# Three of seven doublings of a rotation table moved from GpSimd to ScalarE and TensorE, and one exponential moved from VectorE to ScalarE

## Chip, cores and metric

One Trainium2 chip; the kernel runs as one program on 8 NeuronCores, each with its own share of the batch, without exchange between them. The metric is the device time of the slowest core in microseconds (us). Engines are named as in the profile: PE (TensorE), DVE (VectorE), ACT (ScalarE), POOL (GpSimd), SP (the engine that issues the DMAs).

## The reference

Three layers follow one another. The first builds, from complex poles, a long convolution kernel of 1024 steps for each of 128 heads and each batch element. The second is a small tower of four blocks in which a complex rotation by a fixed phasor per channel and time step takes part. The third is a base product with gated low-rank experts.

```
dt = exp(log_dt);  A = -exp(inv_A_real) + 1j * A_imag;  dtA = A * dt
Cc = B * C * (exp(dtA) - 1) / A
K  = 2 * real(einsum('chn,hnl->chl', Cc, exp(dtA * l)))        # l = 0..1023, H = 128, N = 64
h  = K + tower(layernorm(K))          # 4 layers: y = silu(layernorm(h)); p = tanh|z| * exp(1j*angle(z))
                                      #   convolution of y with p ** t, t = 0..127, then an MLP 128-512-128
out = h + base_and_lora(layernorm(h)) # h @ W_base.T + b + top-2 of 8 rank-16 experts
```

## The kernel before

Each core works on four sequences. The program has a queue for each engine, written out by hand; an engine runs its queue in order, and semaphores tie the queues together. There is no scheduler.

**Front** (0 to 47.7 us of the profiled span). DVE turns the parameters `par` into `lam` (decay) and `psi` (angle), each of 128 partitions by 128 heads. For this it first computes a polynomial exponential of two rows at once, `ex[:, 0:2]`: row 0 is `a_` = exp(inv_A_real), row 1 is `dt_` = exp(log_dt) (L699 to L706: scaling by 1/ln 2, seven series steps, each waiting for the one ahead of it). `low` (a clamped `lam`, L713) releases ACT, which makes powers `mag_f`, `mag_n`, multiples of the angle `turn_n`, `turn_f`, and then sines and cosines in three groups (`trigonometry`, L534 to L537). DVE reduces each group of angles to fractions of a turn (L695, L748), forms the complex weight `w_re`, `w_im` (L751 to L773) from numerators and a modulus that POOL computes (`nu_re`, `nu_im`, `mod`, L415 to L423, signalled by `s_numer`), and multiplies the tables: `seeded(0)` (L778), the weighted inputs `xw` (L786 to L792), `seeded(1)`, `seeded(2)` (L778).

**Batch loop** (47.7 to about 102 us). For 16 groups of eight heads DVE makes `much_d` and `fine_d` (L298, L301, L808), PE multiplies them (L1145, L1146), ACT copies the result out of PSUM into `kt` (L574) and makes `kblk` and `ksq` (L566, L568). DVE has three buffers: batch i waits for PE's batch i-3 (`s_kp`). PE's batch i waits for ACT's copy of batch i-4 (`s_ev`).

**Rotation tables of the tower.** POOL computes, from the phasors in `vecs`, a unit phasor per channel and layer (`cols`, some 25 operations of 128x4), then seven doublings `rotation(n)`, n = 1, 2, 4 ... 64: entries n+1 to 2n of `cos_t` and `sin_t` (128 x 4 layers x 128 steps) are the first n entries turned by entry n, which takes four operations (L407 to L410). At last it scales both tables into `cos_s` and `sin_s` (L427, L428). The tower reads them first at about 110 us.

**Tower** (about 102 to 182 us) and the **base layer** after it follow; no line of them is touched by the change, apart from the tables that they read.

PE also runs, in the front, column means (L1103, L1109) and the centring of a weight (L1126, L1127), which ACT copies into `winm` (L553) at 42.15 us.

Of the kernel before, what the change touches and what calls it, by code (L numbers as in the profile page):

```python
# [16 lines left out]
P = 128  # L17
# [114 lines left out]
def build_program(nc, x1, x2, params, vecs_in, bin_in, win_t, w1_t, w2_t, b2_in, wout_t, wcat_t, bbase_in,  # L132
                  lora_b, out):
    with ExitStack() as ctx:
        def sem(name):
            return ctx.enter_context(nc.semaphore(name))

        def held(stack, name, shape, dt=F32):
            return stack.enter_context(nc.sbuf_tensor(name, shape, dt))
# [108 lines left out]

        s_const, s_ident, s_dve, s_pool = (sem("s_" + n) for n in ("const", "ident", "dve", "pool"))

        (s_lam, s_turns, s_base, s_mult, s_mag, s_half, s_frac, s_abs, s_trig, s_seed, s_poles, s_numer, s_quot,
         s_one, s_weight, s_xt, s_xw) = (
            sem("k_" + n) for n in ("lam", "turns", "base", "mult", "mag", "half", "frac", "abs", "trig", "seed",
                                    "poles", "numer", "quot", "one", "weight", "xt", "xw"))

        s_dq, s_dvm, s_kp, s_ev, s_evd = (sem("g_" + n) for n in ("dq", "dvm", "kp", "ev", "evd"))

# [84 lines left out]
        def _(pool):  # L342
# [57 lines left out]
            def rotation(n):  # L400

                m = min(n, H - 1 - n)

                def by(part):
                    return part[:, :, n:n + 1].unsqueeze(1).broadcast_to([P, 2, NL, m])
                first = turn_t[:, :, :, 1:1 + m]
                tt(tmp_s[:, 0:2, :, 0:m], first, by(cos_t), ALU.mult)  # L407
                step(tt(tmp_s[:, 2:4, :, 0:m], first, by(sin_t), ALU.mult))
                tt(cos_t[:, :, n + 1:n + 1 + m], tmp_s[:, 0, :, 0:m], tmp_s[:, 3, :, 0:m], ALU.subtract)
                step(tt(sin_t[:, :, n + 1:n + 1 + m], tmp_s[:, 1, :, 0:m], tmp_s[:, 2, :, 0:m], ALU.add))  # L410

            b_ = par[:, A_IM]
            pool.wait_ge(s_poles, 1)
            pool.wait_ge(s_par[1], 16)
            tt(mod, a_, a_, ALU.mult)  # L415
            step(tt(na, b_, b_, ALU.mult))
            tt(mod, mod, na, ALU.add)
            tt(nu_re, par[:, B_IM], b_, ALU.mult)
            tt(nb, par[:, B_RE], a_, ALU.mult)
            tt(nu_im, par[:, B_RE], b_, ALU.mult)  # L420
            step(tt(nc_, par[:, B_IM], a_, ALU.mult))
            tt(nu_re, nu_re, nb, ALU.subtract)
            tt(nu_im, nu_im, nc_, ALU.add).then_inc(s_numer, 1)  # L423
# [75 lines left out]
        def _(act):  # L499
            a = nc.scalar.activation  # L500

            act.wait_ge(s_tab, 1)
            a(cols[:, 6], cols[:, 2], ACT.Tanh).then_inc(s_tanh, 1)

            act.wait_ge(s_lam, 1)
            act.wait_ge(s_const, 2)
# [157 lines left out]
        def _(dve):  # L664
# [11 lines left out]
            def exp_whole(x, rows):  # L676
                return ts(en[:, 0:rows], x, 1.0 / LN2, ROUND, ALU.mult, ALU.add)
# [420 lines left out]
        def _(pe):  # L1098
# [310 lines left out]
```

## Time and profile before

| | |
|---|---|
| median of 3 runs | 250.42 us (250.42 to 250.52) |
| the profiled execution's own time | 250.47 us |
| its span, slowest core (core 1) | 248.7 us; the eight cores 247.6 to 248.7 us |
| busy: PE, DVE, ACT, POOL | 198.9, 210.6, 118.7, 102.3 us |
| mean granted TensorE clock, core 1 | 0.958 |

The time of a run is the slowest core's span with about 1.8 us around it. Busy times are sums over stages with different limits, so each stage is read by itself. A start and a duration are given for each group of instructions; where instructions are issued one behind the other, their durations overlap a little, and the distance from one start to the next is the cost.

### The profile page before, as it was taken

How to read it: one execution, taken by the hardware profiler on the slowest of the kernel's cores; microseconds unless marked ns; L12 is line 12 of the kernel's file. 1: busy time of each engine (PE TensorE's matmuls, PEld its weight loads, DVE VectorE, ACT ScalarE, POOL GpSimd, SP SyncE). 2: the span in 40 equal slices, each digit the busy share in tenths (PEclk: the TensorE clock that was granted, in tenths of full speed). 3: DMA queues.
4: the chain of work that ended last, by engine and by line, in shares of the span. 5: the costliest groups of instructions: out<-in, count | busy, mean ns of one | idle time of the engine just before them, and what ended most of it. 6: DMA issues, size and time to landing. Idle time of an engine off the chain costs nothing.

```text
span 248.7 us, 4331 instructions; the slowest of 8 cores (247.6 to 248.7 us)
## 1 busy us (share of the span) xinstructions
PE 198.9 (80%) x1526; PEld 172.3 (69%) x1526; DVE 210.6 (85%) x525; ACT 118.7 (48%) x282; POOL 102.3 (41%) x147
## 2 busy tenths in 40 slices
PE   0568307088698989966899999997999999999992
PEld 0524107088698989723678787876889989999891
DVE  4999999999999997789999889986597976695762
ACT  2499991016666565633667667774325120300100
POOL 6899993000000000145888788887314040050400
PEclk9979967759999999999999999999999999999999
DMA  5999960000000000000000000000000030201102
GB/s 103 298 331 302 342 220 0 0 3 0 3 3 0 3 0 3 1 0 3 0 1 3 1 0 3 0 1 0 4 0 3 0 84 3 86 0 53 34 0 84
DMA packets 5719, 12.27 MB, mean 49 GB/s; under 512 B 577, under 2 KB 3521, under 8 KB 5186
## 3 DMA queue, kind: packets, MB, share of 16 engines
q1 hardware_dynamic: 5698, 12.00, 15.6%
q8 instruction: 12, 0.20, 0.3%
q14 instruction: 9, 0.07, 0.1%
HBM read 9.90 MB, written 2.10 MB: 48 GB/s over the span
## 4 chain that ended last, share of the span: by engine, by line
PE 50%; DVE 39%; issue 5%; ACT 4%; DMA 1%; DVEq 0%
PE psum L1279 6%; PE psum L1281 6%; PE psum L1280 6%; PE psum L1214 6%; PE psum L1206 6%; DVE much_d L298 5%; DVE fine_d L301 5%; PE psum L1145 3%; PE psum L1146 3%; ACT zb L618 2%; PE psum L1161 2%; PE psum L1211 2%; DVE ex L692 2%; DVE res L829 2%; DVE tab_d L778 2%
## 5 line engine op out<-in xcount | busy, mean ns | idle before, releaser
L1145 PE MATMUL psum<-much_d,fine_d 128*64 128x64 f32 x256 | 33.6, 234 | 13.3 <-DVE much_d L808 13.3
L1145 PEld LDWEIGHTS psum<-much_d,fine_d 128*64 128x64 f32 x256 | 27.0, 147 | 14.5 <-DVE much_d L808 14.1
L1279 PE MATMUL psum<-wbh,xh 128*128 128x324 f32 (+1 forms) x96 | 33.4, 348 | 0.0
L1146 PE MATMUL psum<-much_d,fine_d 128*64 128x64 f32 x256 | 32.9, 232 | 0.0
L574 ACT ACTIVATE kt<-psum 64x256 f32<-64x256 f32 (+1 forms) x32 | 19.0, 594 | 29.2 <-PE psum L1146 29.0
L1281 PE MATMUL psum<-wbh,xl 128*128 128x324 f32 (+1 forms) x96 | 32.5, 338 | 0.0
L1280 PE MATMUL psum<-wbl,xh 128*128 128x324 f32 (+1 forms) x96 | 32.5, 338 | 0.0
L433 POOL TENSOR_TENSOR rsk<-rsk,powers 128x3 f32<-128x3 f32 (+1 forms) x2 | 1.4, 716 | 65.8 <-DVE rsk L822 65.8
L1146 PEld LDWEIGHTS psum<-much_d,fine_d 128*64 128x64 f32 x256 | 27.0, 148 | 0.0
L459 POOL TENSOR_TENSOR wbl<-wraw,wbh 128x580 fp32r<-128x580 f32 x16 | 24.8, 1550 | 0.0
L1109 PE MATMUL psum<-wraw,over_l 128*128 128x512 f32 (+1 forms) x48 | 19.0, 537 | 4.2 <-DMA wraw<-wcat_t 4.2
L606 ACT ACTIVATE hid<-psum,vecs 128x128 f32<-128x128 f32 x64 | 18.2, 367 | 7.5 <-PE psum L1206 7.5
L1206 PE MATMUL psum<-zb,w 128*128 128x128 f32 x128 | 18.4, 287 | 3.4 <-ACT zb L618 3.4
L298 DVE TENSOR_TENSOR much_d<-xw,far_d 128x512 f32<-128x512 f32 x32 | 20.6, 684 | 0.1
L301 DVE TENSOR_TENSOR fine_d<-tab_d 128x512 f32<-128x512 f32 x32 | 20.6, 685 | 0.0
L1206 PEld LDWEIGHTS psum<-zb,w 128*128 128x128 f32 x128 | 15.5, 191 | 6.9 <-ACT zb L618 6.9
L1281 PEld LDWEIGHTS psum<-wbh,xl 128*128 128x128 f32 x96 | 18.0, 188 | 1.4
L1279 PEld LDWEIGHTS psum<-wbh,xh 128*128 128x128 f32 x96 | 18.1, 189 | 1.3
L1280 PEld LDWEIGHTS psum<-wbl,xh 128*128 128x128 f32 x96 | 18.1, 188 | 1.3
L494 POOL TENSOR_TENSOR rso<-rso,powers 128x1 f32<-128x1 f32 x4 | 2.6, 646 | 39.5 <-DVE rso L1034 39.5
L1214 PE MATMUL psum<-w,hid 128*128 128x128 f32 x128 | 18.5, 288 | 0.0
L1214 PEld LDWEIGHTS psum<-w,hid 128*128 128x128 f32 x128 | 15.5, 191 | 1.9
(235 smaller groups left out, 512.9 us busy)
## 6 DMA issues: line engine op xcount, KB each, us to landing
wraw<-wcat_t SPq DMA_DIRECT2D x4, 1160.0 KB, 14.9
w<-w_t SPq DMA_DIRECT2D x2, 1024.0 KB
out<-h SPq DMA_DIRECT2D x8, 162.0 KB, 4.0
out<-h SPq DMA_DIRECT2D x4, 188.0 KB, 2.4
winm<-win_t SPq DMA_DIRECT2D x1, 512.0 KB, 6.7
woraw<-wout_t SPq DMA_DIRECT2D x1, 512.0 KB, 13.8
lbraw<-lora_b SPq DMA_DIRECT2D x1, 512.0 KB, 13.7
bbase<-bbase_in SPq DMA_DIRECT2D x1, 512.0 KB, 14.5
```

Of the source, the lines that this page charges most:

```text
L298: yield tt(dst.rearrange("p h (a c) -> p h a c", c=C), xw[:, part, t, :].unsqueeze(2).broadcast_to(wide_x), far[:, part, :, t].rearrange(" ...
L301: yield tt(dst.rearrange("p h (b a) -> p h b a", a=8), near[:, part, 0, t].unsqueeze(2).broadcast_to(wide_p), near[:, 1 - part, 1, t].unsq ...
L459: tt(wbl[:, k, n], wraw[:, k, n], wbh[:, k, n].bitcast(F32), ALU.subtract).then_inc(w_lo, 1)
L574: ins = a(dst, src, ACT.Copy)
L1109: ins = mm(psum[:, bank, 0:cols_.stop - cols_.start], over_l[:], wraw[:, k, cols_], start=(k == 0), stop=(k == A - 1))
L1145: mm(o, fine_d[:, s % DB, 0, h], much, start=True, stop=False)
L1146: ins = mm(o, fine_d[:, s % DB, 1, h], much, start=False, stop=True)
L1206: mm(psum[:, bank, at:at + H], w1[:, lay, f * P:(f + 1) * P], zb[:, u], start=True, stop=True).then_inc(t_w1, 1)
L1214: ins = mm(psum[:, STREAM[c], 0:D], hid[:, u, f], w2[:, lay, f], start=False, stop=(f == FC - 1), skip_group_check=True)
L1279: mm(dst, xh[:, u, k, :], wbh[:, k, o:o + n], start=(k == 0), stop=False)
L1280: mm(dst, xh[:, u, k, :], wbl[:, k, o:o + n], start=False, stop=False)
L1281: return mm(dst, xl[:, u, k, :], wbh[:, k, o:o + n], start=False, stop=(bank == 4 and k == A - 1))
```

## The change

Five edits belong together.

1. On DVE the front exponential is computed for one row (`log_dt`, 128x128) instead of two (128x256). The other row, `a_` = exp(inv_A_real), is one ACTIVATE on ACT, as are the squares `na` and `mod`. These three stand at the head of ACT's queue; DVE and POOL wait for them by `s_ea`.
2. POOL computes the numerators first, ahead of the phasors (`cols`), with seven operations instead of nine; it waits for the second half of the parameters (`s_par[1]`) instead of `vecs`.
3. POOL does the doublings n = 1, 2, 4, 8 alone. For n = 16, 32, 64 ACT multiplies the first n entries by entry n, in eight ACTIVATEs with a scale per partition (`parts`), PE adds and subtracts the products with an identity and a negated identity (`joined`, four matmuls), and ACT copies the sum from PSUM bank 4 (`joined_out`).
4. The two scalings into `cos_s`, `sin_s` are eight ACTIVATEs on ACT.
5. ACT's `Tanh` moves from the head of its queue to a place between `turn_n` and `mag_n`.

```diff
-NPOW = 7
+ON_POOL = (1, 2, 4, 8)
+ON_TENSOR = (16, 32, 64)
...
+            pool.wait_ge(s_par[1], 16)
+            tt(nu_re, par[:, B_IM], b_, ALU.mult)
+            tt(nu_im, par[:, B_RE], b_, ALU.mult)
+            pool.wait_ge(s_ea, 1)
...
+            tt(mod, mod, na, ALU.add).then_inc(s_numer, 1)
+
             pool.wait_ge(s_vecs, 16)
...
-            for k in range(NPOW):
-                rotation(1 << k)
-            scale = vecs[:, SCL:SCL + NL].unsqueeze(2).broadcast_to([P, NL, H])
-            tt(cos_s[:], cos_t, scale, ALU.mult).then_inc(s_tab, 1)
-            tt(sin_s[:], sin_t, scale, ALU.mult).then_inc(s_tab, 1)
+            for n in ON_POOL:
+                last = rotation(n)
+            last.then_inc(s_low, 1)
...
-            act.wait_ge(s_tab, 1)
-            a(cols[:, 6], cols[:, 2], ACT.Tanh).then_inc(s_tanh, 1)
+            act.wait_ge(s_clamp, 1)
+            a(a_, a_, ACT.Exp).then_inc(s_ea, 1)
+            act.wait_ge(s_par[1], 16)
+            a(na, par[:, A_IM], ACT.Square).then_inc(s_ea, 1)
+            act.wait_ge(s_ea, 2)
+            a(mod, a_, ACT.Square).then_inc(s_ea, 1)
...
+            def parts(i):
+
+                n = ON_TENSOR[i]
+                m = min(n, H - 1 - n)
+                for l in range(NL):
+                    for at, part in ((0, cos_t), (2, sin_t)):
+                        ins = a(tmp_s[:, at:at + 2, l, 0:m], turn_t[:, :, l, 1:1 + m], ACT.Copy,
+                                scale=part[:, l, n:n + 1])
+                ins.then_inc(s_parts, 1)
...
+                if s == 0:
+                    joined_out(1)
+                    parts(2)
+                if s == 1:
+                    joined_out(2)
+                    for tab, scaled in ((cos_t, cos_s), (sin_t, sin_s)):
+                        for l in range(NL):
+                            ins = a(scaled[:, l], tab[:, l], ACT.Copy, scale=vec(SCL + l))
+                        ins.then_inc(s_tab, 1)
...
-            step(ts(ex, par[:, INV_A:INV_A + 2], -87.0, 88.0, ALU.max, ALU.min))
-            step(exp_whole(ex, 2))
+            ts(ex, par[:, INV_A:INV_A + 2], -87.0, 88.0, ALU.max, ALU.min).then_inc(s_clamp, 1)
+            dve.wait_ge(s_clamp, 1)
+            log_dt = ex[:, 1:2]
+            step(exp_whole(log_dt, 1))
...
+            dve.wait_ge(s_ea, 1)
             step(stt(lam, a_, -1.0, dt_, ALU.mult, ALU.mult))
...
+            def joined(i):
+
+                n = ON_TENSOR[i]
+                m = min(n, H - 1 - n)
+                pe.wait_ge(s_parts, i + 1)
+                for at, first, second, matrix in ((0, 0, 3, nident), (256, 1, 2, ident)):
+                    o = psum[:, JOINED, at:at + NL * m]
+                    mm(o, ident[:], tmp_s[:, first, :, 0:m], start=True, stop=False)
+                    ins = mm(o, matrix[:], tmp_s[:, second, :, 0:m], start=False, stop=True)
+                ins.then_inc(s_joined, 1)
...
             for s in range(BATCHES):
                 batch(s)
+                if s < 2:
+                    joined(s + 1)
```

POOL's queue at the place behind its fourth doubling, before the change (the last two of three doublings, `rotation(32)` and `rotation(64)`, the two scalings, and the first operation at the batch loop's end; `rotation(16)` stands ahead of them in the same four lines):

```order
L407 TENSOR_TENSOR tmp_s<-turn_t 128x8x32
L408 TENSOR_TENSOR tmp_s<-turn_t 128x8x32
L409 TENSOR_TENSOR turn_t<-tmp_s 128x4x32
L410 TENSOR_TENSOR turn_t<-tmp_s 128x4x32
L407 TENSOR_TENSOR tmp_s<-turn_t 128x8x63
L408 TENSOR_TENSOR tmp_s<-turn_t 128x8x63
L409 TENSOR_TENSOR turn_t<-tmp_s 128x4x63
L410 TENSOR_TENSOR turn_t<-tmp_s 128x4x63
L427 TENSOR_TENSOR cos_s<-turn_t,vecs 128x512
L428 TENSOR_TENSOR sin_s<-turn_t,vecs 128x512
L433 TENSOR_TENSOR rsk<-rsk,powers 128x3
```

Now the same place: behind `rotation(8)` stands at once the operation of the batch loop's end.

```order
L425 TENSOR_TENSOR tmp_s<-turn_t 128x8x8
L426 TENSOR_TENSOR tmp_s<-turn_t 128x8x8
L427 TENSOR_TENSOR turn_t<-tmp_s 128x4x8
L428 TENSOR_TENSOR turn_t<-tmp_s 128x4x8
L440 TENSOR_TENSOR rsk<-rsk,powers 128x3
```

Fourteen operations are gone from here, and POOL has nothing to do from there to the end of the batch loop.

POOL's queue at its first wait for a DMA, now (`wcol` holds the numerators and the modulus, `cols` the phasors; before, the first row here was the first `cols` row):

```order
L382 TENSOR_TENSOR wcol<-par 128x128
L383 TENSOR_TENSOR wcol<-par 128x128
L385 TENSOR_TENSOR wcol<-par,ex 128x128
L386 TENSOR_TENSOR wcol<-par,ex 128x128
L387 TENSOR_TENSOR wcol<-wcol 128x128
L388 TENSOR_TENSOR wcol<-wcol 128x128
L390 TENSOR_TENSOR wcol<-wcol 128x128
L393 TENSOR_TENSOR cols<-vecs 128x4
L394 TENSOR_TENSOR cols<-vecs 128x4
```

The seven wide operations thus stand ahead of the phasors instead of behind them.

ACT's queue from the copy into `winm` over the first two evictions of the batch loop, now (before, `winm` was followed at once by the `kt` rows):

```order
L574 ACTIVATE tmp_s<-turn_t 128x2x16 x8
L591 ACTIVATE winm<-psum 128x8x128
L583 ACTIVATE turn_t<-psum 128x8x16
L574 ACTIVATE tmp_s<-turn_t 128x2x32 x8
L614 ACTIVATE kt<-psum 64x8x32 x2
L583 ACTIVATE turn_t<-psum 128x8x32
L574 ACTIVATE tmp_s<-turn_t 128x2x63 x8
L614 ACTIVATE kt<-psum 64x8x32 x2
L606 ACTIVATE kblk<-kt 128x32x8
L608 ACTIVATE ksq<-kt 128x32x8
L583 ACTIVATE turn_t<-psum 128x8x63
L625 ACTIVATE cos_s<-turn_t,vecs 128x128 x4
```

Sixteen products, three copies from PSUM and, behind the last row, four more scalings now stand between the evictions of batches 0, 1 and 2.

## Rows read from the trace of the kernel before

**Rows 1.** Busy time by stage, core 1: stage, length, PE, PEld, DVE, ACT, POOL, PEclk, DMA

```profile
32.50:47.60 15.10, 5.22 (x32) 5.06 (x32) 15.02 (x10) 5.92 (x8) 6.80 (x4) 0.74 0.15 57
47.60:102.00 54.40, 46.64 (x609) 44.92 (x610) 50.62 (x86) 29.31 (x62) 0.88 (x1) 0.91 0.01 2
```

**Rows 2.** Timeline of DVE, 26.75 to 50.8 us: start, duration, instruction

```profile
26.75 0.50 DVE L760 SCALAR_TENSOR_TENSOR wcol<-col 128x128 f32<-128x128 f32 x1
...
32.53 2.28 DVE L778 TENSOR_TENSOR tab_d<-tab_d,mag_n 128x2048 f32<-128x2048 f32 x1
34.73 1.20 DVE L786 TENSOR_TENSOR xw<-x1s,wcol 128x512 f32<-128x512 f32 x1
...
40.60 0.69 DVE L792 TENSOR_TENSOR xw<-xw,xt 128x512 f32<-128x512 f32 x1
41.20 4.15 DVE L778 TENSOR_TENSOR far_d<-far_d,mag_f 128x3840 f32<-128x3840 f32 x1
...
47.66 1.29 DVE L298 TENSOR_TENSOR much_d<-xw,far_d 128x512 f32<-128x512 f32 x2
...
50.80 1.28 DVE L298 TENSOR_TENSOR much_d<-xw,far_d 128x512 f32<-128x512 f32 x2
```

**Rows 3.** Timeline of POOL: end of the fourth doubling, and its last operations

```profile
25.87 0.25 POOL L410 TENSOR_TENSOR turn_t<-tmp_s 128x32 f32<-128x32 f32 x1
...
32.53 2.85 POOL L409 TENSOR_TENSOR turn_t<-tmp_s 128x252 f32<-128x252 f32 x1
...
37.92 1.49 POOL L428 TENSOR_TENSOR sin_s<-turn_t,vecs 128x512 f32<-128x512 f32 x1
```

**Rows 4.** Timeline of DVE, 3.29 to 12 us: the exponential, two rows and one row wide

```profile
3.29 0.29 DVE L677 TENSOR_SCALAR ex<-ex 128x256 f32<-128x256 f32 x1
...
8.62 0.29 DVE L708 TENSOR_TENSOR col<-par,ex 128x128 f32<-128x128 f32 x1
...
10.67 0.28 DVE L683 SCALAR_TENSOR_TENSOR ex<-ex,col 128x128 f32<-128x128 f32 x1
10.99 0.23 DVE L722 TENSOR_SCALAR col<-col 128x128 f32<-128x128 f32 x1
...
11.74 0.22 DVE L691 TENSOR_SCALAR ex<-ex 128x128 f32<-128x128 f32 x1
11.99 0.29 DVE L726 TENSOR_TENSOR col<-col 128x128 f32<-128x128 f32 x1
```

**Rows 5.** Timeline of POOL: first and last of its nine operations on `wcol`

```profile
12.09 0.45 POOL L415 TENSOR_TENSOR wcol<-ex 128x128 f32<-128x128 f32 x1
...
15.97 0.50 POOL L423 TENSOR_TENSOR wcol<-wcol 128x128 f32<-128x128 f32 x1
```

**Rows 6.** Groups by form, DVE, 12.1 to 16.7 us: count, busy us, mean ns

```profile
L692 DVE SCALAR_TENSOR_TENSOR ex<-ex 128x128 f32<-128x128 f32 x6 | 3.0, 508 | 0.1
```

**Rows 7.** DMA: issue on SP's timeline; issues with KB each and median us to landing

```profile
1.65 0.42 SPq L321 DMA_DIRECT2D par<-params  x1
...
par<-params SPq DMA_DIRECT2D x1, 192.0 KB, 4.6
```

**Rows 8.** Timeline of ACT, front: start, duration, instruction, idle before and its releaser

```profile
9.55 3.10 ACT L509 ACTIVATE mag_f<-col 128x128 f32<-128x128 f32 x15 [2.11 <-DVE col L713]
...
18.20 1.84 ACT L521 ACTIVATE turn_n<-base_t 128x128 f32<-128x128 f32 x7
...
24.89 0.39 ACT L529 ACTIVATE col<-col,vecs 128x128 f32<-128x128 f32 x1
...
27.17 1.13 ACT L537 ACTIVATE tab_d<-tab_d,vecs 128x1024 f32<-128x1024 f32 x1
...
31.68 1.88 ACT L537 ACTIVATE far_d<-far_d,vecs 128x1920 f32<-128x1920 f32 x1
...
35.46 1.13 ACT L537 ACTIVATE tab_d<-tab_d,vecs 128x1024 f32<-128x1024 f32 x1
```

**Rows 9.** Busy time by stage, start of the loop (columns as in rows 1)

```profile
50.90:56.90 6.00, 5.96 (x56) 5.96 (x57) 5.93 (x10) 1.21 (x2) 0.00 (x0) 0.50 0.01 3
```

More of the change, by code:

```diff
@@ L58 @@
 ROTATED = (0, 1, 6, 7)
+JOINED = 4
 PROJECTED = (4, 5, 3, 7)
@@ L184, in build_program @@
         tmp_s = held(front, "tmp_s", [P, 4, NL, H // 2])
+        nident = held(front, "nident", [P, P])
         seeds = ExitStack()
@@ L249, in build_program @@
         s_const, s_ident, s_dve, s_pool = (sem("s_" + n) for n in ("const", "ident", "dve", "pool"))
-        (s_lam, s_turns, s_base, s_mult, s_mag, s_half, s_frac, s_abs, s_trig, s_seed, s_poles, s_numer, s_quot,
+        (s_lam, s_turns, s_base, s_mult, s_mag, s_half, s_frac, s_abs, s_trig, s_seed, s_numer, s_quot,
          s_one, s_weight, s_xt, s_xw) = (
             sem("k_" + n) for n in ("lam", "turns", "base", "mult", "mag", "half", "frac", "abs", "trig", "seed",
-                                    "poles", "numer", "quot", "one", "weight", "xt", "xw"))
+                                    "numer", "quot", "one", "weight", "xt", "xw"))
         s_dq, s_dvm, s_kp, s_ev, s_evd = (sem("g_" + n) for n in ("dq", "dvm", "kp", "ev", "evd"))
@@ L261, in build_program @@
         s_tab, s_tanh = sem("t_tab"), sem("t_tanh")
+        s_clamp, s_ea, s_low, s_nident, s_parts, s_joined, s_turned = (
+            sem("k_" + n) for n in ("clamp", "ea", "low", "nident", "parts", "joined", "turned"))
         (t_bn, t_mv, t_xn, t_tp, t_s) = ([sem(f"t_{n}{w}") for w in "12"] for n in ("bn", "mv", "xn", "tp", "s"))
@@ L373, in _ @@
             (r2, zero, rad, inv, cr, ci, mag, c1, c2, c3, _, _, ire, iim) = (cols[:, i] for i in range(14))
+            b_ = par[:, A_IM]
+            pool.wait_ge(s_par[1], 16)
+            tt(nu_re, par[:, B_IM], b_, ALU.mult)
+            tt(nu_im, par[:, B_RE], b_, ALU.mult)
+            pool.wait_ge(s_ea, 1)
+            tt(nb, par[:, B_RE], a_, ALU.mult)
+            step(tt(nc_, par[:, B_IM], a_, ALU.mult))
+            tt(nu_re, nu_re, nb, ALU.subtract)
+            tt(nu_im, nu_im, nc_, ALU.add)
+            pool.wait_ge(s_ea, 3)
+            tt(mod, mod, na, ALU.add).then_inc(s_numer, 1)
             pool.wait_ge(s_vecs, 16)
@@ L409, in rotation @@
                 tt(cos_t[:, :, n + 1:n + 1 + m], tmp_s[:, 0, :, 0:m], tmp_s[:, 3, :, 0:m], ALU.subtract)
[L410 to L423, printed above, removed]
-            for k in range(NPOW):
-                rotation(1 << k)
-            scale = vecs[:, SCL:SCL + NL].unsqueeze(2).broadcast_to([P, NL, H])
-            tt(cos_s[:], cos_t, scale, ALU.mult).then_inc(s_tab, 1)
-            tt(sin_s[:], sin_t, scale, ALU.mult).then_inc(s_tab, 1)
+                ins = tt(sin_t[:, :, n + 1:n + 1 + m], tmp_s[:, 1, :, 0:m], tmp_s[:, 2, :, 0:m], ALU.add)
+                if n < ON_POOL[-1]:
+                    step(ins)
+                return ins
+            for n in ON_POOL:
+                last = rotation(n)
+            last.then_inc(s_low, 1)
             def kernel_rstd(i):
@@ L522, in _ @@
             ins.then_inc(s_mult, 1)
+            act.wait_ge(s_tab, 1)
+            a(cols[:, 6], cols[:, 2], ACT.Tanh).then_inc(s_tanh, 1)
             for half in range(2):
@@ L550, in _, with joined_out @@
             a(wsum[:, EARLY_COLUMNS], psum[:, 0, :], ACT.Copy, scale=float(L)).then_inc(w_sums, 1)
+            act.wait_ge(s_ident, 1)
+            a(nident[:], ident[:], ACT.Copy, scale=-1.0).then_inc(s_nident, 1)
+            def parts(i):
[6 more added lines that the diff above has]
+                ins.then_inc(s_parts, 1)
+            def joined_out(i):
+                n = ON_TENSOR[i]
+                m = min(n, H - 1 - n)
+                act.wait_ge(s_joined, i + 1)
+                a(turn_t[:, :, :, n + 1:n + 1 + m],
+                  psum[:, JOINED, :].rearrange("p (x n) -> p x n", x=2)[:, :, 0:NL * m].rearrange(
+                      "p x (l m) -> p x l m", l=NL), ACT.Copy).then_inc(s_turned, 1)
+                act.wait_ge(s_turned, i + 1)
+            act.wait_ge(s_low, 1)
+            parts(0)
             act.wait_ge(s_wcen, 1)
             a(winm[:, :, 0:D], psum[:, 2:4, :].rearrange("p b (k d) -> p (b k) d", d=D), ACT.Copy).then_inc(s_winc, 1)
+            joined_out(0)
+            parts(1)
             def projected(s):
@@ L698, in _ @@
             dve.wait_ge(s_par[0], 16)
-            step(ts(ex, par[:, INV_A:INV_A + 2], -87.0, 88.0, ALU.max, ALU.min))
-            step(exp_whole(ex, 2))
-            step(exp_whole_back(2))
-            step(exp_rest(ex, 2))
-            step(exp_rest_low(2))
+            ts(ex, par[:, INV_A:INV_A + 2], -87.0, 88.0, ALU.max, ALU.min).then_inc(s_clamp, 1)
+            dve.wait_ge(s_clamp, 1)
+            log_dt = ex[:, 1:2]
+            step(exp_whole(log_dt, 1))
+            step(exp_whole_back(1))
+            step(exp_rest(log_dt, 1))
+            step(exp_rest_low(1))
             for i in range(len(EXP_TERMS)):
-                step(exp_series(i, 2))
-            step(stt(ex, eq, 1.0, es, ALU.add, ALU.mult))
+                step(exp_series(i, 1))
+            step(stt(dt_, eq[:, 0], 1.0, es[:, 0], ALU.add, ALU.mult))
             dve.wait_ge(s_par[1], 16)
-            tt(psi, par[:, A_IM], dt_, ALU.mult).then_inc(s_poles, 1)
+            tt(psi, par[:, A_IM], dt_, ALU.mult)
+            dve.wait_ge(s_ea, 1)
             step(stt(lam, a_, -1.0, dt_, ALU.mult, ALU.mult))
@@ L1128, in _ @@
             ins.then_inc(s_wcen, 1)
+            def joined(i):
+                n = ON_TENSOR[i]
+                m = min(n, H - 1 - n)
+                pe.wait_ge(s_parts, i + 1)
[4 more added lines that the diff above has]
+                ins.then_inc(s_joined, 1)
+            pe.wait_ge(s_nident, 1)
+            joined(0)
             def batch(s):
```

## The prediction

> **What bounds the kernel now.** I read the busy times by stage first. From 32.5 to 47.6 us DVE is busy 15.02 of 15.10, and in the batch loop 50.62 of 54.40, while ACT has 29.31 there and POOL next to nothing [rows 1]. So DVE bounds the front and the loop, and the moment at which the loop begins, 47.66 on its timeline [rows 2], decides when all that follows begins. The tower behind the loop is not touched; it starts earlier or later by what the front does.
>
> Then I read DVE's timeline beside POOL's. The six products of 128x512 that form the weighted inputs run from 34.73 to 41.20, though the last of them, at 40.60, takes only 0.60 to the next start [rows 2]. POOL's last operation ends at 39.41, between the two [rows 3]. In the other direction POOL's operation of 128x252 at 32.53 lasts 2.85 us, and DVE's L778 begins at the same 32.53 and hands over at 34.73 [rows 2, 3]. Where both engines are in wide operations on SBUF they take turns. So POOL's doublings, which nobody needs before the tower, cost DVE time on the path.
>
> **Term 1, the exponential one row wide.** With two rows it goes from 3.29 to 8.62, 5.33 us, in four scalings and nine two-input operations that each wait for the one before. One row wide a two-input step costs 0.32 (10.67 to 10.99) and a scaling 0.25 (11.74 to 11.99) [rows 4]. So 9 x 0.32 + 4 x 0.25 = 3.88: 1.45 gained, if POOL is quiet.
>
> **Term 2, POOL's products earlier.** Before, nine of them lay between 12.09 and 16.47, 0.49 each [rows 5], and a DVE step of the same width took 0.51 there instead of 0.28 [rows 4, 6]. Now seven start when the second half of the parameters lands: issued at 1.65, landing 4.6 later, 6.25 [rows 7]. They last 7 x 0.49 = 3.4 us, to 9.7. DVE loses 0.23 per contended step, one step in about 0.55, so 3.4 / 0.55 x 0.23 = 1.4, where it lost 4.4 / 0.55 x 0.23 = 1.8 before: 0.4 gained. But the loss now lies ahead of `lam`, which releases ACT. Undisturbed, ACT would start at 9.55 - 1.45 = 8.1 [rows 8]. If all DVE work from 6.25 to there is slowed by 0.55 / 0.32, 1.85 us becomes 3.2 and ACT starts at 9.4. I take 9.1, nearer to the contended end, since POOL's seven follow one another: 0.45 earlier.
>
> **Term 3, ACT's chain.** It runs without a gap from there to the sines. `Tanh`, now inside it, costs about 0.2 (the small operations at 18.20 take 0.26 each [rows 8]), and a little is lost where the angle from a contended DVE comes late, say 0.1. So all of ACT's ends move up by about 0.15; bounds 0.9 earlier and 0.2 later. The exponential and the two squares lie before 7 us, when ACT waited anyway; they cost nothing, and would cost their length if the parameters came after `lam`.
>
> **Term 4, the weight and the first table.** L760 needs DVE, 26.75 - 1.45 - 0.4 = 24.9, and ACT's half-angle sines, 24.89 + 0.39 - 0.15 = 25.1 [rows 2, 8]. Ten operations of 128x128 from L760 to L778 took 5.78 with POOL in its wide doublings. With POOL quiet they take between 10 x 0.20 = 2.0 (all issued without a wait) and 10 x 0.32 = 3.2; half of them wait, 2.6. That gives 27.7. L778 also needs ACT's first group, 27.17 + 1.13 - 0.15 = 28.15 [rows 8]. So ACT becomes the last to arrive: L778 at 28.2 instead of 32.53, 4.3 gained, terms 1 to 3 included. POOL's fourth doubling ended at 26.12 [rows 3]; should it now end 2 us later, its small operations fall beside L760 to L773, and at 0.23 for each of some four steps cost up to 0.9.
>
> **Term 5, the weighted inputs.** Six operations at 0.60 and a short wait, 3.7, instead of 41.20 - 34.73 = 6.47: 2.75 gained. The next two tables follow at 28.2 + 2.2 + 3.7 = 34.1 and 38.2. ACT delivers their sines at 31.68 + 1.88 - 0.15 = 33.4 and 35.46 + 1.13 - 0.15 = 36.4 [rows 8]: no wait.
>
> **Sum.** 4.3 + 2.75 = 7.05; the loop begins at 40.6.
>
> **What the moved doublings cost where they land.** ACT gets 24 products, 8 scalings, three copies and the negated identity. A small operation costs 0.26 (no pointer) to 0.39 (scale per partition) [rows 8]; at 0.3 the 32 take 9.6. The first eight and the identity fall where ACT waits for PE's centring. Some 8 fall into the loop's head. ACT has 54.40 - 29.31 = 25 us free in the loop [rows 1], half a batch's time in each batch, and DVE does not wait for ACT but for PE, three buffers back. PE's three joins stand between batches. At the head of the loop PE runs at granted clock 0.50, the 1.2 GHz level, and does 56 of its rows in 6.0 us [rows 9], so 3.4 per batch of 32 rows against DVE's 3.14 (47.66 to 50.80) [rows 2]. DVE's batch 5 at 40.6 + 5 x 3.14 = 56.3 is the first that can feel it: it needs PE's batch 2. Batch 0 from 43.8 ends at 47.2; join 1 (four matmuls twice as wide, at most 16 row times of 0.107, 1.7) at 48.9; batch 1 at 52.3; then join 2, which needs ACT's third products: eviction 1.2, copy, 8 x 0.39 after 47.2, so about 52, at most 3.4 long; batch 2. If the clock rises about 6 us after the start as before, join 2 and batch 2 run at half these times and end near 56. So I put this cost at nothing, with 2.8 as its upper bound if the low clock lasted through batch 2 (3.4 + 3.4 after 52.3 is 59.1, against 56.3). Where the loop begins at once behind the centring, the clock may not fall at all.
>
> **The time.** 250.47 - 7.05 = 243.4 us on the profiled execution, which is the runs' median within 0.05 us. A difference under 0.2% (0.5 us) would be no change.
>
> **The rivals.** (a) *POOL's products hold `lam` back by their whole length.* The rows show a DVE step longer by 0.23 beside a POOL operation of 0.49, about half of it [rows 5, 6]. Should each of the five or so steps from 6.25 to `lam` now come behind a POOL operation that has just begun, each loses 0.49 instead of 0.23, and ACT starts 1.2 later than I took, at 10.3. Its first group ends at 29.3, L778 gains 3.15, the sum is 5.9: 244.6. Against it stands the mean of 508 ns over six steps [rows 6]. The Trainium skill, "SBUF — State Buffer", section "Who interferes with whom", speaks for it: a VectorE instruction with two SBUF inputs and a GpSimd instruction that reads SBUF exclude one another for the whole instruction, and whichever is issued second is blocked until the other ends. By that rule the whole 0.49 is lost wherever DVE comes just behind; the trace's 0.23 says that on the mean it comes in the middle.
>
> (b) *The joins hold the loop.* PE late by 1 to 2.8 at batch 5, as worked out: 244.4 to 246.2. For it: the low clock at the head [rows 9]. Against it: DVE's three buffers, and that this PE idle before the loop shrinks.
>
> (c) *DVE's slow stretch is not POOL's doing.* Then terms 4 and 5 stay as they are and only terms 1 and 2 are left, 1.85: 248.6. Against it: the 0.60 right after POOL's last operation.
>
> (d) *Slower.* PE's clock stays at the low level far into the loop. PE is busy 46.64 there at a mean clock of 0.91 [rows 1]; at 0.50 that is 85, or 5.3 per batch with its share of projections, against 3.14. The first five batches carry no projection and lose 3.4 - 3.14, some 0.3 each; from batch 5 on each loses 2.2, and DVE's buffers cover about 0.9. So the gain is eaten when three of the later ones are slow, some 25 us into the loop, and with the low clock through batch 9 the loss is 5 x 0.3 + 5 x 2.2 - 0.9 = 11.6: 255.0. Against it: in the loop before, the low level lasted 6 us, and the mean is 0.91.
>
> **How the numbers follow.** Forecast, gain 6.4 to 8.0 (the low end with POOL's doublings beside the weight, the high end with ACT 0.9 earlier and DVE's own path deciding): 0.72, own range 242.4 to 244.1. (a) 0.13. (b) 0.06. (c) 0.03. (d) 0.03. More gain than 8: 0.03. The range reaches over (a) to 245.0 and down to 242.2. Slower is (d), 0.03; no change is the half of (c) in which terms 1 and 2 are lost beside POOL too, 0.02; the rest is faster, 0.95.
>
> **What the next profile would show.** Term 1: the step to `psi` before 8 us. Term 2: POOL's first products near 6.3 and DVE steps near 0.5 beside them. Term 3: ACT's first powers at 9.1 and the first group's end near 28.1. Term 4: DVE idle a few tenths ahead of the first L778-like operation, at 28.2. Term 5: products at 0.6 each. The loop's first products at 40.6, no idle DVE in it, and everything behind it 7 us earlier. I am wrong if POOL still works beside the weight, if `lam` comes after 9.6, or if DVE waits for PE inside the loop.

## The result, and the profile after

The changed kernel takes 243.62 us, the median of four runs (243.25 to 244.10), where the kernel before, run beside it on the same chip, takes 250.42 (250.37 to 250.52). The ratio is 0.9729, 95% interval 0.9709 to 0.9750: 6.8 us faster. Forecast were 243.4 us and a range of 242.2 to 245.0. Medians here and below leave out three executions of the kernel before, of 269.72 to 271.39 us, in which the cores of one die show a lower granted clock.

The page of the kernel after was taken on its slowest core, core 4, in an execution of 244.1 us. First its head and the busy time of each engine:

```profile
span 242.3 us, 4402 instructions; the slowest of 8 cores (240.8 to 242.3 us)
PE 203.4 (84%) x1550; PEld 176.2 (73%) x1550; DVE 202.5 (84%) x525; ACT 128.9 (53%) x321; POOL 88.1 (36%) x131
```

The stage before the loop and the loop itself, with the columns of [rows 1]:

```profile
32.50:40.60 8.10, 4.33 (x20) 4.37 (x21) 7.99 (x5) 6.17 (x16) 0.00 (x0) 0.50 0.30 105
40.60:95.00 54.40, 50.48 (x648) 47.54 (x646) 50.63 (x88) 38.16 (x90) 0.88 (x1) 0.99 0.01 2
```

The stage that took 15.10 us from 32.50 now ends some 7 us earlier, and POOL does nothing in it. In the loop DVE is as busy as before, 50.63 of 54.40. ACT has 8.85 us more to do, and PE's mean clock is 0.99 where it was 0.91.

DVE's timeline of the kernel after (start, duration, instruction, and in brackets idle time ahead of it with its releaser). L830 is the line that was L778 in [rows 2], L838 to L844 were L786 to L792, and L304 was L298:

```profile
7.62 0.49 DVE L759 TENSOR_TENSOR col<-par,ex 128x128 f32<-128x128 f32 x1
...
24.80 0.39 DVE L812 SCALAR_TENSOR_TENSOR wcol<-col 128x128 f32<-128x128 f32 x1
...
27.35 0.28 DVE L825 TENSOR_TENSOR wcol<-wcol 128x128 f32<-128x128 f32 x1
27.77 2.29 DVE L830 TENSOR_TENSOR tab_d<-tab_d,mag_n 128x2048 f32<-128x2048 f32 x1
29.98 0.68 DVE L838 TENSOR_TENSOR xw<-x1s,wcol 128x512 f32<-128x512 f32 x1
...
33.72 4.15 DVE L830 TENSOR_TENSOR far_d<-far_d,mag_f 128x3840 f32<-128x3840 f32 x1
...
40.18 1.29 DVE L304 TENSOR_TENSOR much_d<-xw,far_d 128x512 f32<-128x512 f32 x2
...
55.85 1.28 DVE L304 TENSOR_TENSOR much_d<-xw,far_d 128x512 f32<-128x512 f32 x2
```

The first table product starts at 27.77 (32.53 before), the six products take 29.98 to 33.72, 3.74 us (6.47 before), and the loop begins at 40.18 on this core (47.66 on the core of [rows 2]; 47.37 on core 4 of before). Batch 5, at 55.85, starts with no idle time ahead of it.

Rows 2 are from core 1, and the cores of the kernel before differ. On core 4 the lines look like this:

```profile
34.98 2.28 DVE L778 TENSOR_TENSOR tab_d<-tab_d,mag_n 128x2048 f32<-128x2048 f32 x1
37.18 0.68 DVE L786 TENSOR_TENSOR xw<-x1s,wcol 128x512 f32<-128x512 f32 x1
```

There the ten operations of the weight, from L760 on, took 7.63 us (27.35 to 34.98), where core 1 has 5.78, and the six products 3.73, where core 1 has 6.47: POOL had ended at 34.91, before the products began. Cores 0, 3, 5 and 6 are like core 4, and core 2 lies between. On core 7 POOL worked on to 45.07, and DVE's last two table products took 4.99 and 3.12 instead of 4.15 and 2.28. All the same the loop began between 47.27 and 47.95 on all eight cores. Which DVE operations POOL lengthens depends on when the two meet; what it costs in all is much the same.

POOL's timeline: its first product and the end of its last doubling. The next thing it does is in the loop.

```profile
5.61 0.46 POOL L382 TENSOR_TENSOR wcol<-par 128x128 f32<-128x128 f32 x1 [2.64 <-DMA par<-params]
...
25.65 0.31 POOL L428 TENSOR_TENSOR turn_t<-tmp_s 128x32 f32<-128x32 f32 x1
93.00 0.88 POOL L440 TENSOR_TENSOR rsk<-rsk,powers 128x3 f32<-128x3 f32 x1 [67.04 <-DVE rsk L874]
```

ACT's timeline: the start of the powers, that of `turn_f` (L529 was L518), `Tanh` in its new place, the end of the first group of half-angle sines, and the second and third sets of small products in the loop:

```profile
9.16 3.10 ACT L520 ACTIVATE mag_f<-col 128x128 f32<-128x128 f32 x15 [2.96 <-DVE col L765]
...
14.52 3.09 ACT L529 ACTIVATE turn_f<-base_t 128x128 f32<-128x128 f32 x15
...
19.18 0.21 ACT L535 ACTIVATE cols<-cols 128x4 f32<-128x4 f32 x1
19.24 3.50 ACT L538 ACTIVATE mag_n<-col 128x128 f32<-128x128 f32 x14
...
26.54 1.13 ACT L550 ACTIVATE tab_d<-tab_d,vecs 128x1024 f32<-128x1024 f32 x1
...
44.02 2.03 ACT L574 ACTIVATE tmp_s<-turn_t 128x64 f32<-128x64 f32 x8
...
47.72 2.44 ACT L574 ACTIVATE tmp_s<-turn_t 128x126 f32<-128x126 f32 x8
```

PE's timeline: the second and third join, which stand between the loop's first batches, and the first pair of batch 2 behind them:

```profile
46.10 0.49 PE L1189 MATMUL psum<-tmp_s,ident 128*128 128x128 f32 x2 [0.50 <-ACT tmp_s L574]
...
50.21 0.69 PE L1189 MATMUL psum<-tmp_s,ident 128*128 128x252 f32 x2 [0.94 <-ACT tmp_s L574]
...
52.11 0.33 PE L1211 MATMUL psum<-much_d,fine_d 128*64 128x64 f32 x2
```

PE waits 0.50 and 0.94 us for ACT's products at the two joins, and DVE's batches go on without a gap. In the loop DVE waits for PE once, 1.84 us at its end (92.24 on this core), and that wait was there before too (1.84 at 99.73 on core 1).

### The profile page after: what moved, and what is told of

Read it like the earlier page. It is cut to its first block, busy times and chain, and to the rows that moved or that the text cites. A ratio compares the mean times of both kernels' runs of the same rounds, so it can differ in the third digit from the quotient of the medians.

```text
span 242.3 us, 4402 instructions; the slowest of 8 cores (240.8 to 242.3 us)
## 1 busy us (share of the span) xinstructions
PE 203.4 (84%) x1550; PEld 176.2 (73%) x1550; DVE 202.5 (84%) x525; ACT 128.9 (53%) x321; POOL 88.1 (36%) x131
## 4 chain that ended last, share of the span: by engine, by line
PE 52%; DVE 28%; ACT 11%; issue 5%; DMA 1%; DVEq 0%
PE psum L1274 7%; PE psum L1282 7%; PE psum L1347 6%; PE psum L1349 6%; PE psum L1348 6%; DVE much_d L304 5%; DVE fine_d L307 5%; PE psum L1211 3%; PE psum L1212 3%; ACT zb L667 3%; PE psum L1227 2%; PE psum L1279 2%; DVE res L881 2%; DVE far_d L830 2%; DVE much_d L860 2%
## 5 line engine op out<-in xcount | busy, mean ns | idle before, releaser
L1211 PE MATMUL psum<-much_d,fine_d 128*64 128x64 f32 x256 | 31.1, 224 | 2.5 <-DVE much_d L860 2.5
L1212 PE MATMUL psum<-much_d,fine_d 128*64 128x64 f32 x256 | 30.5, 222 | 0.0
L1211 PEld LDWEIGHTS psum<-much_d,fine_d 128*64 128x64 f32 x256 | 25.1, 138 | 3.9 <-DVE much_d L860 2.9
L1212 PEld LDWEIGHTS psum<-much_d,fine_d 128*64 128x64 f32 x256 | 25.1, 138 | 0.0
L1161 PE MATMUL psum<-wraw,over_l 128*128 128x512 f32 (+1 forms) x48 | 19.7, 556 | 5.5 <-DMA wraw<-wcat_t 5.5
L1274 PE MATMUL psum<-zb,w 128*128 128x128 f32 x128 | 18.9, 292 | 3.3 <-ACT zb L667 3.1
L1274 PEld LDWEIGHTS psum<-zb,w 128*128 128x128 f32 x128 | 16.0, 196 | 6.9 <-ACT zb L667 6.9
L304 DVE TENSOR_TENSOR much_d<-xw,far_d 128x512 f32<-128x512 f32 x32 | 20.6, 684 | 0.1
L1282 PE MATMUL psum<-w,hid 128*128 128x128 f32 x128 | 19.2, 295 | 0.0
L1282 PEld LDWEIGHTS psum<-w,hid 128*128 128x128 f32 x128 | 16.1, 197 | 1.9
L1161 PEld LDWEIGHTS psum<-wraw,over_l 128*128 128x128 f32 x48 | 8.5, 216 | 12.4 <-DMA wraw<-wcat_t 7.6
```

Source lines behind the costliest of these rows:

```text
L304: yield tt(dst.rearrange("p h (a c) -> p h a c", c=C), xw[:, part, t, :].unsqueeze(2).broadcast_to(wide_x), far[:, part, :, t].rearrange(" ...
L1161: ins = mm(psum[:, bank, 0:cols_.stop - cols_.start], over_l[:], wraw[:, k, cols_], start=(k == 0), stop=(k == A - 1))
L1274: mm(psum[:, bank, at:at + H], w1[:, lay, f * P:(f + 1) * P], zb[:, u], start=True, stop=True).then_inc(t_w1, 1)
L1282: ins = mm(psum[:, STREAM[c], 0:D], hid[:, u, f], w2[:, lay, f], start=False, stop=(f == FC - 1), skip_group_check=True)
```

## The experiments

Seven runs were made in two sets, each set on one chip with the kernel before beside it (medians 250.46 us in the first, 250.27 in the second). A gain read from the ratio differs by some tenths of a us from the difference of the medians; where it does, both are given. The changed kernel itself was run again in the second set.

**One half of the change alone: the wide doublings and the scaling on ACT and PE.** The exponential stays two rows wide on DVE, `Tanh` stands first on ACT, and POOL's products stay behind the phasors.

```
-            a(a_, a_, ACT.Exp).then_inc(s_ea, 1)
...
+            act.wait_ge(s_tab, 1)
+            a(cols[:, 6], cols[:, 2], ACT.Tanh).then_inc(s_tanh, 1)
...
-            ts(ex, par[:, INV_A:INV_A + 2], -87.0, 88.0, ALU.max, ALU.min).then_inc(s_clamp, 1)
...
+            step(ts(ex, par[:, INV_A:INV_A + 2], -87.0, 88.0, ALU.max, ALU.min))
+            step(exp_whole(ex, 2))
```

> Only the doublings and scalings are moved to ACT and PE; the exponential, the numerators and Tanh stay as before. Theory (the gain is DVE freed of POOL's wide operations): the release of ACT stays near 9.5 us, L760's counterpart near 26.7, ten operations then take 2.7 instead of 5.8, so the first table product starts near 29.4, the loop near 41.8, and the time is 244.5 to 245.0. Rival (the shorter exponential and ACT's earlier start carry the gain): the loop stays above 46 and the time above 248.

Measured: 244.82 us (244.60 to 244.93), ratio 0.9762 (0.9742 to 0.9782). DVE's timeline of this kernel, its first table product, the first product of the weighted inputs and the loop's start:

```profile
29.83 2.28 DVE L821 TENSOR_TENSOR tab_d<-tab_d,mag_n 128x2048 f32<-128x2048 f32 x1
32.03 0.69 DVE L829 TENSOR_TENSOR xw<-x1s,wcol 128x512 f32<-128x512 f32 x1
...
42.22 1.29 DVE L304 TENSOR_TENSOR much_d<-xw,far_d 128x512 f32<-128x512 f32 x2
```

The products take 0.69 each. On the mean of the eight cores the loop begins at 41.78, 5.76 us earlier than before (47.54); on this core, 4, at 42.22 instead of 47.37. This half alone brings 5.6 us by the medians (250.46 less 244.82) and 6.0 by the ratio, where the whole change brought 6.8 and, in its second run, 7.1 to 7.2. Rival (c), by which DVE's slow stretch had another cause than POOL, is refuted.

**The other half alone: exponential and products as in the change, all doublings and the scaling on POOL.**

```
-            for n in ON_POOL:
-                last = rotation(n)
-            last.then_inc(s_low, 1)
+            for n in ON_POOL + ON_TENSOR:
+                step(rotation(n)) if n == ON_POOL[-1] or n > ON_POOL[-1] else rotation(n)
...
+            tt(cos_s[:], cos_t, scale, ALU.mult).then_inc(s_tab, 1)
+            tt(sin_s[:], sin_t, scale, ALU.mult).then_inc(s_tab, 1)
...
-            joined_out(0)
-            parts(1)
...
-                if s < 2:
-                    joined(s + 1)
```

> Only the exponential, the numerators and Tanh are changed; POOL does all seven doublings and both scalings as before. Theory: POOL is still in wide operations to about 39, DVE's products of 128x512 still take 1.1 to 1.5 us each, the loop begins between 45.5 and 46.5 and the time is 248.3 to 249.3. Rival: 243.5 to 245.5.

Measured: 249.34 us (249.30 to 249.36), ratio 0.9943 (0.9924 to 0.9962), at the upper edge of what was expected. DVE's timeline and then POOL's, of this kernel:

```profile
27.95 2.71 DVE L795 TENSOR_TENSOR tab_d<-tab_d,mag_n 128x2048 f32<-128x2048 f32 x1
30.57 1.11 DVE L803 TENSOR_TENSOR xw<-x1s,wcol 128x512 f32<-128x512 f32 x1
...
37.37 4.67 DVE L795 TENSOR_TENSOR far_d<-far_d,mag_f 128x3840 f32<-128x3840 f32 x1
41.97 3.12 DVE L795 TENSOR_TENSOR tab_d<-tab_d,mag_n 128x2048 f32<-128x2048 f32 x1
45.19 1.95 DVE L304 TENSOR_TENSOR much_d<-xw,far_d 128x512 f32<-128x512 f32 x2
```

```profile
38.10 4.84 POOL L436 TENSOR_TENSOR cos_s<-turn_t,vecs 128x512 f32<-128x512 f32 x1
42.91 3.09 POOL L437 TENSOR_TENSOR sin_s<-turn_t,vecs 128x512 f32<-128x512 f32 x1
```

The first table product comes almost as early as in the changed kernel, 27.95. Then POOL's wide operations take most of the gain back, and here they reach past the loop's start: the two scalings, 1.49 us for one in [rows 3], last 4.84 and 3.09. The first ends 0.90 behind DVE's table product that began at 37.37 and ended at 42.04, the second 0.91 behind the one that ended at 45.09. The loop's first pair of products lasts 1.95 instead of 1.29. So the loop begins at 45.19 here (45.5 to 46.5 were expected), and at 45.52 on the mean of the cores, 2.0 us earlier than before, but only part of that reaches the end: this half is worth 1.1 us by the medians (250.46 less 249.34) and 1.4 by the ratio.

**The whole change, and beside it the removed operations on POOL once more, on data that nobody reads.** POOL does the wide doublings and the scaling in a buffer that is still empty then; ACT and PE do the real ones. ACT waits for POOL's end behind its second set of products, and POOL (to 38.51 below) is done long before ACT comes there. A memset of 128x1024 at the start fills the buffer.

```
+            g.memset(kt[:, 0:2], 0.5)
...
+            for n in ON_TENSOR:
...
+                tt(tmp_d[:, 0:2, :, 0:m], some, by_c, ALU.mult)
+                step(tt(tmp_d[:, 2:4, :, 0:m], some, by_s, ALU.mult))
+                tt(shade[:, 0, :, n + 1:n + 1 + m], tmp_d[:, 0, :, 0:m], tmp_d[:, 3, :, 0:m], ALU.subtract)
+                step(tt(shade[:, 1, :, n + 1:n + 1 + m], tmp_d[:, 1, :, 0:m], tmp_d[:, 2, :, 0:m], ALU.add))
...
+            tt(out_d[:, 0], shade[:, 0], scale, ALU.mult)
+            tt(out_d[:, 1], shade[:, 1], scale, ALU.mult).then_inc(s_low, 1)
```

> The changed kernel, in which POOL also runs the three doublings and two scalings that it was relieved of, on constants in memory that nobody reads (added work; the tables still come by ACT and PE). Theory: POOL busy to about 39 takes DVE's time back, terms 4 and 5 are lost but for the two us of the earlier start: loop at 45.5 to 46.5, time 248.3 to 249.5. Rival (the moved work itself, not its place on POOL, slowed DVE): no change against the changed kernel, 243.3 to 244.2.

Measured: 249.82 us (249.56 to 250.42, ten runs), ratio 0.9968 (0.9954 to 0.9982), just above what was expected. DVE's timeline of this kernel, then POOL's:

```profile
2.92 1.09 DVE L767 TENSOR_SCALAR ex<-par 128x256 f32<-128x256 f32 x1 [2.92 <-DMA par<-params]
...
26.12 0.28 DVE L831 SCALAR_TENSOR_TENSOR wcol<-col 128x128 f32<-128x128 f32 x1
...
31.61 2.28 DVE L849 TENSOR_TENSOR tab_d<-tab_d,mag_n 128x2048 f32<-128x2048 f32 x1
33.82 1.21 DVE L857 TENSOR_TENSOR xw<-x1s,wcol 128x512 f32<-128x512 f32 x1
...
40.29 4.15 DVE L849 TENSOR_TENSOR far_d<-far_d,mag_f 128x3840 f32<-128x3840 f32 x1
...
46.75 1.29 DVE L304 TENSOR_TENSOR much_d<-xw,far_d 128x512 f32<-128x512 f32 x2
```

```profile
31.62 2.85 POOL L449 TENSOR_TENSOR kt<-kt 128x252 f32<-128x252 f32 x1
...
37.02 1.49 POOL L453 TENSOR_TENSOR kt<-kt,vecs 128x512 f32<-128x512 f32 x1
```

Against the changed kernel the loop begins 6.57 us later on this core, 5 (6.36 on the mean of the cores), and the rows split it: 1.32 up to the weight's L831 (the counterpart of L812 at 24.80), 2.52 in the ten operations of the weight (26.12 to 31.61 is 5.49, where the changed kernel has 2.97), and 2.73 in the six products (33.82 to 40.29 is 6.47, as in [rows 2], where it has 3.74). 5.25 us are thus POOL's operations alone, which hand over nothing that DVE needs. Of the 1.32, 0.80 is the first instruction, 1.09 instead of 0.29: the added memset pushed POOL's other memsets to the moment at which the parameters land. That part belongs to the experiment, not to the doublings; the rest of the 1.32 is not split here.

The Trainium skill, "SBUF — State Buffer", section "Who interferes with whom", says that a DVE instruction with two inputs in SBUF contends with a POOL instruction that reads SBUF, and that whichever is issued first has the shared ports for its whole instruction while the other is blocked. The rows agree: POOL's operation at 31.62 was issued 0.01 behind DVE's at 31.61, which ends at 33.89, and POOL's ends 0.58 after that.

**The changed kernel again, in the second set.**

> The changed kernel once more, beside the three that follow: 243.2 to 244.1.

Measured: 243.22 us (242.87 to 243.67, five runs) against 250.27, ratio 0.9711 (0.9691 to 0.9731).

**POOL's products behind the phasors, the rest as in the change.** The two blocks only change places.

```
+            pool.wait_ge(s_vecs, 16)
+            step(tt(r2, v(ZRE), v(ZRE), ALU.mult))
...
             b_ = par[:, A_IM]
             pool.wait_ge(s_par[1], 16)
...
-            pool.wait_ge(s_vecs, 16)
-            step(tt(r2, v(ZRE), v(ZRE), ALU.mult))
...
             for n in ON_POOL:
```

> The changed kernel with POOL's seven numerator operations behind the phasors instead of ahead of them. The release of ACT then comes undisturbed, near 8.0 instead of 9.1, and ACT's first group of sines about 1.0 earlier. Theory (DVE's own work decides since it and ACT arrive within 0.2 us of one another; the contention costs DVE the same wherever it lies): DVE loses its 1.4 us at 11 to 15 instead of 5.5 to 9, the loop begins only 0.1 to 0.4 earlier, the time is 243.0 to 243.6. Rival (ACT's chain decides the front, as term 4 has it): the loop begins 0.8 to 1.0 earlier, 242.6 to 242.9.

Measured: 243.44 us (243.16 to 243.92), ratio 0.9724 (0.9704 to 0.9744), the same as the changed kernel beside it. ACT's timeline of this kernel, its start and the end of the first group of sines, then a DVE step beside POOL's products, the last operation of the weight and the first table product:

```profile
8.03 3.10 ACT L520 ACTIVATE mag_f<-col 128x128 f32<-128x128 f32 x15 [2.29 <-DVE col L765]
11.47 2.57 ACT L525 ACTIVATE turn_n<-col,vecs 128x128 f32<-128x128 f32 x8 [0.33 <-DVE col L778]
...
26.36 1.13 ACT L550 ACTIVATE tab_d<-tab_d,vecs 128x1024 f32<-128x1024 f32 x1
```

```profile
11.36 0.54 DVE L741 SCALAR_TENSOR_TENSOR ex<-ex 128x128 f32<-128x128 f32 x1
...
27.74 0.28 DVE L825 TENSOR_TENSOR wcol<-wcol 128x128 f32<-128x128 f32 x1
27.94 2.28 DVE L830 TENSOR_TENSOR tab_d<-tab_d,mag_n 128x2048 f32<-128x2048 f32 x1
```

ACT starts 1.13 us earlier than in the changed kernel, at 8.03, and next to nothing of it is left. Waits for DVE's delayed angle use most of it up, so that ACT's group ends at 27.49 instead of 27.67; and DVE, whose slow steps now lie at 10 to 14 us instead of 6 to 9, ends the weight at 28.02, after ACT. Its table product follows 0.20 behind the start of L825, without a wait, so here DVE's own work decides. The loop begins 0.1 us earlier on the mean of the cores (40.11, against 40.20 in the changed kernel beside it). The contended time is paid wherever it lies, and the new order of POOL's products is no part of the gain that can be measured.

**Twice the small products on ACT at the loop's head**, the second copy into memory that is read by nobody at that time.

```
                         ins = a(tmp_s[:, at:at + 2, l, 0:m], turn_t[:, :, l, 1:1 + m], ACT.Copy,
                                 scale=part[:, l, n:n + 1])
+                        if i:
...
+                            ins = a(dump.rearrange("p (x m) -> p x m", x=2), turn_t[:, :, l, 1:1 + m], ACT.Copy,
+                                    scale=part[:, l, n:n + 1])
```

> The changed kernel with each of the 16 ScalarE products at the loop's head done a second time into memory that nobody reads (added work, 4.5 us). By the changed kernel's trace join 2 then starts near 54.6 instead of 50.2, PE's batch 2 ends near 58.3, and DVE's batch 5, ready at 55.9, waits about 2.4: time 245.5 to 246.5. If DVE's three buffers cover more than that: 243.3 to 244.2.

Measured: 246.87 us (246.58 to 247.26), ratio 0.9852 (0.9831 to 0.9873), 3.65 more than the changed kernel beside it and above what was expected. PE's timeline of this kernel at the two joins, DVE's batch 5, and a window (columns as in [rows 1]):

```profile
48.25 0.49 PE L1194 MATMUL psum<-tmp_s,ident 128*128 128x128 f32 x2 [2.42 <-ACT res L579]
...
54.80 0.69 PE L1194 MATMUL psum<-tmp_s,ident 128*128 128x252 f32 x2 [1.86 <-ACT sin_s L579]
```

```profile
60.37 1.29 DVE L304 TENSOR_TENSOR much_d<-xw,far_d 128x512 f32<-128x512 f32 x2 [4.18 <-PE psum L1217]
```

```profile
54.80:60.40 5.60, 5.60 (x44) 4.77 (x45) 1.38 (x4) 4.71 (x13) 0.00 (x0) 0.70 0.00 0
```

The mechanism of rival (b) exists, but not with the products of the change: with twice as many DVE waits 4.18 us at batch 5 on this core (2.81 to 4.54 on the eight), the very place that the prediction named. The expected wait was 2.4. Join 2 starts where it was expected (54.80, expected 54.6); but the join and the batch behind it take 5.6 us instead of the 3.7 reckoned, at a mean granted clock of 0.70, and that is the rest. So there is a reserve: in the changed kernel PE's batch 2 starts at 52.11, lasts 2.1 and is done some 1.7 us before DVE's batch 5 at 55.85, and that does not cover a doubling of ACT's 4.47 us of products (2.03 and 2.44).

**The second and third of the moved doublings (n = 32 and 64) and their joins left out**, with constants in the part of the tables that they would fill; so the rotation tables of the tower are not computed.

```
             last.then_inc(s_low, 1)
+            g.memset(turn_t[:, :, :, 33:H], 0.5).then_inc(s_turned, 1)
...
-            parts(1)
...
-                    joined_out(1)
-                    parts(2)
...
-                if s < 2:
-                    joined(s + 1)
```

> The changed kernel without the doublings for n = 32 and 64 (left out: the tables hold a constant from entry 33 on); the scalings stay. Theory (the moved work costs nothing where it lands): the loop is as long as in the changed kernel and the time 243.3 to 244.0. Rival b (the joins hold the loop): up to 1 us less, below 242.8.

Measured: 243.40 us (243.21 to 243.49), ratio 0.9715 (0.9695 to 0.9735). Without joins in the loop the time is that of the changed kernel, 243.22. Where these two land they cost nothing that can be measured, and rival (b) falls. The first join and the scalings stay in this run.

No version was faster than the changed kernel by more than the spread of its runs.

## Why the prediction was right

The total is right to 0.2 us (the second run gives 243.22, as near), and its mechanism was shown: POOL's wide operations were DVE's slow stretch. Some steps were off, and that their errors cancel is in part luck. Step by step:

- **Term 1** held: `psi` at 7.62, predicted before 8, 8.62 before. The price of 3.88 for the exponential with POOL quiet is borne out by the run with POOL's products behind, where it takes 3.91 (3.18 to 7.09); in the changed kernel it takes 4.45, as POOL's products lie beside its end.
- **Term 2** held. ACT starts at 9.16, predicted 9.1 (9.12 to 9.55 on the eight cores; on their mean 0.32 earlier than before, where 0.45 was reckoned), and the DVE steps beside POOL take 0.42 to 0.54. Undisturbed, ACT was to start at 8.1; with POOL's products behind it starts at 8.03. POOL's products began at 5.61, earlier than the 6.25 reckoned. Rival (a), ACT at 10.3, did not occur.
- **Term 3 was mis-sized, and one of its parts had the wrong sign.** ACT's chain was to end 0.15 earlier; its first group ends at 27.67 instead of 28.30, 0.63 earlier. `Tanh` was put at 0.2, as the duration of a small operation, but in a queue the next start counts: 19.18 to 19.24, 0.06. A late angle was to cost 0.1 now. In fact it had cost ACT time before: the prediction took the old chain to run without a gap, but `turn_f` began at 15.19 on core 1, just behind DVE's angle, which ended at 15.16 beside POOL's products:

```profile
14.60 0.56 DVE L736 TENSOR_TENSOR base_t<-base_t,base_w 128x256 f32<-128x256 f32 x1
```

```profile
15.19 3.10 ACT L518 ACTIVATE turn_f<-base_t 128x128 f32<-128x128 f32 x15
```

 From the start of the powers that is 5.64 us (9.55 to 15.19); now it is 5.36 (9.16 to 14.52), as the angle is ready at 13.63. So 0.39 come from the earlier start and 0.28 from this wait, less 0.06 for `Tanh`.
- **Term 4 came out as described, 0.4 earlier.** ACT was to be the last to arrive, and DVE to wait a few tenths for it, at 28.2. ACT ends its group at 27.67, and the table product starts 0.10 behind, at 27.77. That is 0.42 behind the start of L825, where the run with POOL's products behind, in which ACT is earlier, has 0.20: DVE waits 0.2 us for ACT. It is the same on all eight cores (0.37 to 0.43, against 0.20 to 0.21). But it is close: with ACT a little earlier DVE decides. From L812 to the table product 2.97 us pass instead of the 2.6 reckoned for ten operations; 0.2 of this is the wait, and 0.1 the first operation, 0.39 beside POOL's last small doubling, which ends at 25.96.
- **Term 5** held for core 1: 3.74 for the six products, predicted 3.7, no waits behind them. The run with the dead doublings gives 6.47 back. But the 2.75 gained here are core 1's. On cores 0, 3, 4, 5 and 6 the products took 3.7 before as well, and the whole gain lies in the weight (on core 4 the first table product moves from 34.98 to 27.77, 7.21). The prediction read one core; that the sum of terms 4 and 5 is nearly the same on the others it had not reckoned.
- **The loop's start** was predicted for 40.6. It is 40.11 to 40.54 on the eight cores; the mean gain there is 7.23 (47.54 less 40.30, means over the eight first L304 or L298), where 7.05 was the sum. On core 1, whose rows the sum uses, the gain is 7.53 (47.66 less 40.13), and the difference of 0.48 is that of term 3: the first table product comes at 27.73 there, predicted 28.2.
- **The moved doublings at nothing** held, with another ground than reckoned. The low clock at the head of the loop, with which the sum lived up to batch 2, did not appear: PE comes from the centring straight into the first join and the first batch, and the low level falls on the centring alone (0.50 from 36.8 to 41.9 us). Rival (d) falls with it: the loop's mean clock is 0.99. One window of the kernel after, to be held against [rows 9]:

```profile
43.30:47.00 3.70, 3.20 (x43) 2.99 (x42) 3.67 (x7) 3.66 (x12) 0.00 (x0) 1.00 0.00 0
```

 The small products in the loop cost 0.25 and 0.31 each (2.03/8, 2.44/8), the scalings 0.32, near the 0.3 assumed.
- **"Everything behind it 7 us earlier" held on seven cores and not on the eighth.** From the loop's start to the end of the span seven cores take 200.5 to 201.0 us, core 4 202.1; before, all eight took 200.3 to 201.1. The mean of the spans fell by 6.96 (248.21 to 241.25), but in this execution the time is that of core 4. So the slightly larger gain at the loop's start and this core's loss nearly cancel, which is luck. Core 4 differs from the others in the tower. One of its windows:

```profile
164.00:167.00 3.00, 3.00 (x15) 2.40 (x13) 0.80 (x3) 1.33 (x5) 3.00 (x5) 0.63 0.00 0
```

 The granted clock falls to 0.63 there and is 0.81 in the next 3 us, while PE is busy nearly all the time; on the other seven cores it is 1.00 from 117.7 to 172.7. That this dip costs core 4 its 1.3 us was not shown: in the second execution of the same kernel core 0 has such a dip too, and takes 201.1 from the loop's start, where core 5, without one, takes 201.7. What brings it on stays open.

## What to carry to other kernels

When an instruction on the engine that bounds a stage lasts twice as long as its twin a few microseconds later, look for the engine that stopped in between, even if it hands over nothing; moving its wide work to other engines was worth 5.6 to 6.0 of some 7 us here, and putting it back as dead work cost DVE 5.25 that its rows show directly. Moving contended work to another time on the same two engines was worth nothing. Read more than one core: which of the operations are lengthened differed from core to core, and only the sum was steady. Before moving work into a gap, work out which later instruction feels it first and how much reserve it has: here it was batch 5 with under 2 us, and doubling the products found just that place.

## What the runs showed of the hardware

- PE's clock at the head of the loop depends on what PE did before. Where the centring runs straight into the loop, the granted clock is 1.00 from 43.3 us on; before, where PE had waited 8.83 us ahead of the loop, it was 0.50 over the first 6 us [rows 9]. After the waits of 2.42 and 1.86 us in the run with twice the products it falls again, to a mean of 0.70 over 5.6 us.
- An operation on POOL may last as long as the rest of a long one on DVE and its own time: 4.84 us for a scaling of 128x512, issued at 38.10, that ends 0.90 behind a DVE product of 4.67 us.
- Short memsets on POOL hold DVE up too: its first instruction took 1.09 us beside four of them instead of 0.29.
